# The attention block of a four-block graph network on one core: dense products moved from float32 to split pairs in the rounded float32 format

### What does this kernel compute?

```python
def _L3_gnn_ref(x, edge_index, ...):            # N, H, D, C, L = 625, 8, 64, 512, 2
    enc = x
    for l in range(L):
        q = (x @ Wq[l] + bq[l]).reshape(N, H, D)   # and k, v likewise
        a = (q[dst] * k[src]).sum(-1) * scale
        e = jnp.exp(a - segment_max(a, dst)[dst])
        alpha = e / (segment_sum(e, dst)[dst] + 1e-16)
        agg = segment_sum(alpha[:, :, None] * v[src], dst).reshape(N, C)
        x = agg + (x @ Ws[l] + bs[l]) + enc
    x = layer_norm(x, ln_g, ln_b)
    x = jax.nn.relu(x @ W1 + b1) @ W2 + b2 + x
    x = layer_norm(x, ln_g, ln_b)
    return x + enc
```

### What was edited?

Each float32 operand of the block's dense products is written as an upper part in the rounded float32 format (`hi`) and a rest (`lo`). Projections and MLP products become three matmuls (hi x hi, hi x lo, lo x hi). For the scores, the two parts of q for a head lie on the two halves of the partitions, against k's hi (both halves) and then k's lo; for the values the two parts lie side by side in the columns and meet the hi and the lo of the transposed probabilities. Those are two matmuls per half of 314 columns. The two result halves of a head are added by a float32 matmul against a "fold" matrix, 64 columns wide, which takes the place of the transposes of the pairs of heads. ScalarE writes the hi parts and VectorE the lo parts, GpSimd the lo parts of the MLP weights. Loads are issued one weight at a time and earlier, the layer loop is unrolled, VectorE's maximum is taken with its sign and scale already applied, and its list now has, per step, the mask of two steps on and then the rest of this step's transposed probabilities.

```diff
+        w3_raw = [place("wq_raw", [P, KD, D], F32, xT_at), in_arena("wk_raw", 25216, [P, KD, D], F32),
+                 in_arena("wv_raw", 29312, [P, KD, D], F32)]
+        w3_raw.append(w3_raw[1])
+        w3_lo = [place("wq_lo", [P, KD, D], FR, xT_at), in_arena("wk_lo", 25216, [P, KD, D]),
+                in_arena("wv_lo", 29312, [P, KD, D])]
+        w3_lo.append(w3_lo[1])
+        w3_hi = [in_arena("wq_hi", 15072, [P, KD, D]), in_arena("wk_hi", 27264, [P, KD, D]),
+                in_arena("wv_hi", 31360, [P, KD, D])]
+        w3_hi.append(w3_hi[1])
...
+            for n, (lo, raw, hi) in enumerate(((mlp1_lo, mlp1_raw, mlp1_hi), (mlp2_lo, mlp2_raw, mlp2_hi))):
+                for k in range(hi.shape[1]):
+                    pool.wait_ge(mlp_hi_out, n * KD + k + 1)
+                    g.tensor_tensor(lo[:, k, :], raw[:, k, :], hi[:, k, :].bitcast(F32), ALU.subtract
+                                    ).then_inc(mlp_lo_out[n], 1)
...
+            sp.wait_ge(msg_ready, done(CH + AHEAD - 1))
+            sp.wait_ge(h_ready, 1)
+            sp.wait_ge(xt_psum, 2 * NT + 1)
+            load_w(0, 0)
+            load_columns(0)
+            load_bias_rows(0)
+            sp.dma_start(mb1_c[:, :], p3["b1"]).then_inc(l3_rows, 16)
             sp.wait_ge(back_psum, NT)
+            load_w(0, 1)
+            load_w(0, 2)
+            sp.wait_ge(proj, KD)
+            load_w(1, 0)
+            sp.wait_ge(proj, 2 * KD)
+            load_w(0, 3)
+            sp.wait_ge(qk_hi_out, 2 * KD)
+            sp.wait_ge(qk_lo_out, 2 * KD)
+            load_columns(1)
+            sp.wait_ge(vs_out, 2 * NT)
+            load_bias_rows(1)
+            sp.wait_ge(mixed_part, STEPS)
+            load_w(1, 1)
+            load_w(1, 2)
+            sp.wait_ge(proj, PROJS + KD)
             for to, row in ((mb2_row, p3["b2"]), (ln_g, p3["ln_g"]), (ln_b, p3["ln_b"])):
                 load_rows(sp, to, row, l3_rows, T)
+            sp.wait_ge(proj, PROJS + 2 * KD)
+            load_w(1, 3)
+            sp.wait_ge(score_psum, 2 * STEPS)
+            sp.dma_start(mlp1_raw[:, :, :], p3["W1"]).then_inc(mlp_in[0], 16)
+            sp.dma_start(mlp2_raw[:, :, :], p3["W2"]).then_inc(mlp_in[1], 16)
...
+        def three(out_, a, b, start, stop):
+
+            for n, (i, j) in enumerate(((0, 0), (0, 1), (1, 0))):
+                mm = nc.tensor.matmul(out_, a[i], b[j], start=start and n == 0, stop=stop and n == 2)
+            return mm
...
                 for w in range(2):
                     for m in range(KD):
+                        u = w * KD + m
+                        if u >= 4:
+                            pe.wait_ge(qk_hi_out, l * 2 * KD + u - 3)
+                            pe.wait_ge(qk_lo_out, l * 2 * KD + u - 3)
+                        for k in range(KD):
+                            if m == 0:
+                                pe.wait_ge(w3_lo_out, split_done(l, w, k))
+                            for h in range(2):
+                                mm = three(PS[:, u % 4 * 2 + h, 0:NH],
+                                           [part[w][:, k, m * P:(m + 1) * P] for part in (w3_hi, w3_lo)],
+                                           [part[:, k, h * NH:(h + 1) * NH] for part in (x3_hi, x3_lo)],
+                                           k == 0, k == KD - 1)
+                        mm.then_inc(proj, 1)
...
                 def score(n):
 
                     h, t = divmod(n, NT)
-                    pe.wait_ge(score_out, through(l * STEPS + n - 2))
-                    for at, m in HALVES_B:
-                        mm = t_.matmul(PS[0:T, n % 2 * 2 + at // 512, 0:m], q_t[h % 2][:, h // 2, t * T:(t + 1) * T],
-                                       k_t[:, h // 2, at:at + m], start=True, stop=True)
+                    if n >= 2:
+                        pe.wait_ge(score_out, l * STEPS + n - 1)
+                    for a in range(2):
+                        for part in (k_hi, k_lo):
+                            mm = t_.matmul(PS[0:T, n % 2 * 2 + a, 0:NH], q_s[:, h, t * T:(t + 1) * T],
+                                           part[:, h, a * NH:(a + 1) * NH], start=(part is k_hi), stop=(part is k_lo))
                     mm.then_inc(score_psum, 1)
 
                 def turn(n):
 
-                    pe.wait_ge(probs_out, through(l * STEPS + n))
-                    pe.wait_ge(turn_out, through(l * STEPS + n - 1))
+                    pe.wait_ge(probs_out, l * STEPS + n + 1)
+                    if n >= 1:
+                        pe.wait_ge(turn_hi, l * STEPS + n)
+                        pe.wait_ge(turn_lo, l * STEPS + n)
                     for st in range(NT):
                         mm = t_.transpose(PS[0:T, 4 + st // 4, st % 4 * P:st % 4 * P + T],
                                           probs[:, n % 2, st * T:(st + 1) * T], identT)
@@ -1517,13 +1600,14 @@
 
                     h, st = divmod(n, NT)
                     if st == 0:
-                        pe.wait_ge(turn_out, through(l * STEPS + n + NT - 1))
-                        if h % 2 == 0 and h > 0:
-                            pe.wait_ge(pair_out, l * KD + h // 2)
-                    for at, m in HALVES_B:
-                        mm = t_.matmul(PS[:, 6 + at // 512, 0:m], val[:, st, h * P:(h + 1) * P],
-                                       probs_t[:, h % 2, st * N + at:st * N + at + m],
-                                       start=(h % 2 == 0 and st == 0), stop=(h % 2 == 1 and st == NT - 1))
+                        pe.wait_ge(turn_hi, l * STEPS + (h + 1) * NT)
+                        pe.wait_ge(turn_lo, l * STEPS + (h + 1) * NT)
+                        if h > 0:
+                            pe.wait_ge(mixed_out, l * HEADS + h)
+                    for a in range(2):
+                        for i, part in enumerate(probs_t[h % 2]):
+                            mm = t_.matmul(PS[:, 6 + a, 0:NH], val[:, st, h, :], part[:, st, a * NH:(a + 1) * NH],
+                                           start=(st == 0 and i == 0), stop=(st == NT - 1 and i == 1))
                     mm.then_inc(mixed_part, 1)
...
                 for n in range(STEPS - NT, STEPS):
                     mix(n)
+                pe.wait_ge(score_out, l * STEPS + STEPS)
+                pe.wait_ge(mixed_out, l * HEADS + HEADS)
                 for t in range(NT):
+                    for h in range(HEADS):
+                        mm = t_.matmul(PS[0:T, t, h * HD:(h + 1) * HD], mixed_h[:, h, t * T:(t + 1) * T], fold[:, :],
+                                       start=True, stop=True)
                     mm.then_inc(heads_psum, 1)
...
                 def exponent(n):
+                    act.wait_ge(score_out, l * STEPS + n + 1)
+                    if n >= 2:
+                        act.wait_ge(turn_psum, l * STEPS + n - 1)
+                    a_.activation(probs[:, n % 2, :], scores[:, n % 2, :], ACT.Exp, bias=top[:, n % 4:n % 4 + 1], scale=-1.0,
+                                  accum_out=denom[:, n % NT, n // NT:n // NT + 1]).then_inc(probs_out, 1)
+
+                def keep_hi(n):
+                    act.wait_ge(turn_psum, l * STEPS + n + 1)
                     h, t = divmod(n, NT)
                     if t == 0 and h >= 2:
+                        act.wait_ge(mixed_part, l * STEPS + (h - 1) * NT)
+                    a_.copy(probs_t[h % 2][0][:, :, t * T:(t + 1) * T], turned_probs()).then_inc(turn_hi, 1)
 
                 exponent(0)
                 for n in range(STEPS):
                     if n + 1 < STEPS:
                         exponent(n + 1)
+                    keep_hi(n)
...
+            for k in range(KD):
+                a_.copy(mlp1_hi[:, k, :], mlp1_raw[:, k, :]).then_inc(mlp_hi_out, 1)
+            act.wait_ge(heads_psum, LAYERS * NT)
+            act.wait_ge(mlp_in[1], 16)
+            for k in range(2 * KD):
+                a_.copy(mlp2_hi[:, k, :], mlp2_raw[:, k, :]).then_inc(mlp_hi_out, 1)
...
+                def rest_of_w(w, k=None):
+                    dve.wait_ge(w3_hi_out, split_done(l, w, k or 0))
+                    at = slice(0, KD) if k is None else slice(k, k + 1)
+                    v.tensor_tensor(w3_lo[w][:, at, :], w3_raw[w][:, at, :], w3_hi[w][:, at, :].bitcast(F32),
+                                    ALU.subtract).then_inc(w3_lo_out, 1)
+
+                def rest_of_head(to, hi, psum, bias):
+                    return v.scalar_tensor_tensor(out=in_halves(to), in0=psum, scalar=bias, in1=in_halves(hi).bitcast(F32),
+                                                  op0=ALU.add, op1=ALU.subtract)
+
+                def half_rows(h):
+                    return slice(h * HD, (h + 1) * HD)
+
+                for k in range(KD):
+                    rest_of_w(0, k)
+                dve_x_lo(dve, l)
+                rest_of_w(1)
                 for m in range(KD):
+                    dve.wait_ge(qk_hi_out, l * 2 * KD + m + 1)
+                    for h in range(2):
+                        rows_ = half_rows(h)
```

(241 more changed lines are left out.)

233 lines of the change are left out of this document (100 added, 133 removed).

### Where does the old version spend its time?

The page is one execution under the profiler, slowest core; times in us unless marked ns, Lnnn a source line. Parts: engine busy times, 40 slices in busy tenths (PEclk is TensorE's granted clock), DMA queues, the critical chain, the costliest instruction groups (busy, mean ns, idle before and its releaser), DMA issues.

```text
span 1876.7 us, 24233 instructions
## 1 busy us (share of the span) xinstructions
PE 1538.4 (82%) x6434; PEld 1076.6 (57%) x6434; DVE 897.1 (48%) x1881; ACT 730.0 (39%) x1619; POOL 451.5 (24%) x394
## 2 busy tenths in 40 slices
PE   3468888729999799997399999988498988999594
PEld 3356666518888688885255555565355656466361
DVE  7601111116666766674598888821213331333604
ACT  1123223217777543441266666623213542155210
POOL 6127667730000100000266666610000000000000
PEclk9778999859999899998699999999699998999797
DMA  4465455333000133323376666700302000200000
GB/s 124 157 231 153 145 160 160 108 115 126 0 0 0 43 122 118 115 95 113 108 206 198 199 194 202 198 10 0 117 0 101 1 0 0 89 0 0 1 1 27
DMA packets 76723, 175.35 MB, mean 93 GB/s; under 512 B 14064, under 2 KB 27876, under 8 KB 72333
## 3 DMA queue, kind: packets, MB, share of 16 engines
q1 hardware_dynamic: 52765, 116.04, 18.1%
q0 software_dynamic: 23920, 58.85, 11.7%
HBM read 137.68 MB, written 37.00 MB: 93 GB/s over the span
## 4 chain that ended last, share of the span: by engine, by line
PE 59%; POOL 12%; DMA 8%; DVE 8%; issue 7%; SPq 3%; ACT 2%; DVEq 0%; ACTq 0%; POOLq 0%; PEldq 0%
POOL sorted_rows L489 11%; PE PS L627 10%; PE PS L568 7%; PE PS L1524 4%; PE PS L1503 4%; PE PS L1478 4%; PE PS L1489 4%; PE PS L561 4%; DMA arena<-x_plus_b_e,xT 3%; PE PS L1512 3%; PE PS L1185 3%; PE PS L1190 2%; PE PS L1252 2%; PE PS L1562 2%; PE PS L1555 2%
## 5 line engine op out<-in xcount | busy, mean ns | idle before, releaser
L1134 POOL DMA_INDIRECT arena<-x_plus_b_e,xT x203 | 201.4, 992 | 379.1 <-DMA xT<-sorted_rows 290.3
L489 POOL DMA_INDIRECT sorted_rows<-annex,pairs x160 | 199.8, 1249 | 99.7 <-issue 99.7
L540 PE MATMUL PS<-mat_hi,x_hi 128*125 128x512 f32 x340 | 145.3, 427 | 76.9 <-ACT annex L659 44.4
L1338 DVE TENSOR_TENSOR arena<-PS,arena 128x512 f32<-128x512 f32 x203 | 140.1, 690 | 35.4 <-PE PS L1177 13.2
L561 PE MATMUL PS<-hot_src,hot_dst 128*125 128x512 f32 (+1 forms) x400 | 101.7, 335 | 56.7 <-DVE hot_src L869 56.7
L540 PE MATMUL PS<-mat_lo,x_hi 128*125 128x512 f32 x340 | 142.6, 419 | 0.0
L540 PE MATMUL PS<-mat_hi,x_lo 128*125 128x512 f32 x340 | 141.6, 416 | 0.0
L1588 ACT ACTIVATE arena<-arena 125x625 f32<-125x625 f32 x80 | 65.4, 817 | 178.9 <-DVE arena L1676 178.9
L1672 DVE CUSTOM_DVE_ANT_0 arena<-PS,pairs 125x625 f32<-125x625 f32 x80 | 64.6, 808 | 142.3 <-PE PS L1503 141.9
L540 PEld LDWEIGHTS PS<-mat_hi,x_hi 128*125 128x125 f32 x340 | 68.0, 200 | 102.0 <-ACT annex L659 51.1
L1176 PE MATMUL PS<-w_e_hi,attr_t 128*128 128x512 f32 x203 | 123.4, 608 | 0.0
(11 more groups left out here) (225 smaller groups left out, 3105.3 us busy)
## 6 DMA issues: line engine op xcount, KB each, us to landing
x_times_w<-annex SPq DMA_DIRECT2D x17, 1250.0 KB
arena<-x_times_w SPq DMA_DIRECT2D x17, 1250.0 KB
wadj<-in_L_W_rel SPq DMA_DIRECT2D x8, 1024.0 KB, 16.5
arena<-in_L_W_rel SPq DMA_DIRECT2D x8, 1024.0 KB, 16.5
annex<-in_L_W SPq DMA_DIRECT2D x4, 2048.0 KB, 9.9
sorted_rows<-wadj SPq DMA_DIRECT2D x16, 442.0 KB, 6.6
xT<-sorted_rows SPq DMA_DIRECT2D x103, 68.0 KB
annex<-sorted_rows SPq DMA_DIRECT2D x5, 1360.0 KB, 5.9
```

The source lines that it names most:

```text
L489: g.indirect_dma_start(out=table, out_offset=bass.IndirectOffsetOnAxis(ap=pos_i[:, c:c + 1], axis=0), in_=rows[:, c, :], in_offset=None).t ...
L540: mm = nc.tensor.matmul(PS[0:T, bank_of(j, t), :], a[:, at:at + T], b[:, k, :], start=(k == 0 and n == 0), stop=(k == KD - 1 and n == 2))
L1134: g.indirect_dma_start(out=x_src[:, j, :], out_offset=None, in_=xb_rows, in_offset=bass.IndirectOffsetOnAxis(ap=row_buf[:, j, SRCI:SRCI + ...
L1338: v.tensor_tensor(msg_in[:, j % 4, :], PS[:, edge_bank(j), :], x_src[:, j, :], ALU.add).then_inc(msg_sum, 1)
```

### How fast was the old version?

| | |
|---|---|
| median of three runs | 1892.39 us (1889.78 to 1893.02) |
| the profiled execution: device span | 1876.7 us |
| TensorE matmul busy (PE) | 1538.4 us, 82% |
| TensorE weight load busy (PEld) | 1076.6 us, 57% |
| VectorE busy (DVE) | 897.1 us, 48% |
| ScalarE busy (ACT) | 730.0 us, 39% |
| GpSimd busy (POOL) | 451.5 us, 24% |
| share of TensorE in the chain of work that ended last | 59% |

### What was predicted before the run?

TensorE was taken to lead nearly throughout the last block. Savings and give-backs of about -47 us and +80 us for the attention steps gave +33, plus a few for narrow matmuls: 1930 us, range 1885 to 2000.

### Faster or slower?

The edit cost 4.2% of the run time.

The changed kernel takes 1971.47 us (median of four, 1966.18 to 1976.27) against 1892.7 us: 1.042 times the kernel before, 95% interval 1.039 to 1.046, or 79 us more. The prediction said 38 us more.

The account below looks back on a forecast made before the run.

Parts of the forecast that it names:

- serial ring: Attention steps: transposes, value product, scores, mask, lo part and handovers follow serially, 4.0 us a step; +80 us for two layers.
- the price of the clock: Attention steps, upward risk outside the sum: TensorE half busy, at half clock near 5.9 us a step; kernel could pass 2000 us.
- narrow matmuls: Matmuls too narrow to reach their column rate: a few us added to the sum of +33 us.
- looser ring: Attention steps, strongest rival: only transposes, hi copy and lo part follow each other, 2.7 us; about 1830 us; faster 0.13.
- Projections: Last block's projections: cheaper TensorE products lose about 8 us each, 32 us for both layers.
- MLP: Last block's two MLP products: cheaper on TensorE, together about 15 us less.
- Ahead of the MLP: Before the MLP: extra splits and biases give back some 9 us.
- Loading ahead: Start of the last block: loading Wq ahead saves about 9 us.

### Why was the prediction right in direction and too small?

The forecast was 38 us more, and 79 came. Its mechanism, a serial ring through the attention steps, was right. What failed is the price of the clock: TensorE at half clock for part of the steps stood at nothing in the sum and cost 44 us. The savings in projections and MLP were also forecast 20 us too large, of which a lump of some 5 us for narrow matmuls gave back a part. The ring itself was priced 24 us too high, and this hid some of the rest: errors of opposite sign brought the number nearer than its terms were. The terms as measured add up to 78 us (100.2 for the steps, -20.5, -6.6, -11.0 and +15.6 for the others below), beside the 79 of the medians.

The main cause of the slower time is the order of work in the attention steps, and this is shown. ScalarE writes the upper part of each step's transposed probabilities (the hi copy) and VectorE then the rest (the lo part). VectorE's list has the mask of step n+2 ahead of the lo part of step n; the scores for that mask stand on TensorE behind step n's transposes and a value product; and the next transposes wait for the lo part, because all steps transpose into the same two PSUM banks. So each step became one serial ring of 3.68 us where the kernel before took about 3.1 us a step. With the scores put one step earlier on TensorE and nothing else changed, the kernel took 1839.39 us instead of 1971.47; with the lo part and the hi copy put ahead of mask and exponent instead, 1837.39 us. Both are 0.97 times the kernel before, so the change as a whole pays once the ring is broken. The forecast had named such a looser ring as its main rival and priced it at about 1830 us; the order that was written doesn't have it, but the reordered ones do. What a second pair of banks for the transposes would do wasn't tried. The Trainium skill, "PSUM — Partial Sum Buffer", section "Engine vs sequencer instructions", says that the queues of ScalarE, VectorE and GpSimd are strict first-in-first-out and that matmuls keep program order. By that rule an instruction at the head of a list holds back a later one that is ready, and the traces agree: in the changed kernel a hi copy ended at 1440.15 us and its lo part began at 1441.36, after the mask that began at 1440.63; with the list swapped it begins 0.02 us after the hi copy.

Point by point:

- **The ring: right, priced too high.** The forecast put a full-clock turn at 4.0 us; it took 3.68, since handovers and the accumulator read added about 0.1 us and not 0.5. The forecast of 163 us for a layer's steps at full clock compares with 151.7 and 152.0 us in the kernel with the idle time filled. So this term was too high, +80 us forecast for two layers against +56 (303.7 less 247.5).
- **The clock: the step that failed.** Half clock was named only as a way upwards and had no place in the sum. In the kernel before, TensorE was busy 116 of 122 us in layer 0's steps at a clock of 1.00. In the changed kernel it was busy 105 of 175 us and its granted clock was 0.76 there, with stretches of 5.20 us a turn at half clock between stretches of 3.68. With six matmuls added to each step the clock was 0.99 and the two layers' steps took 44 us less (347.7 to 303.7), the whole kernel 52 us less. The steps thus cost 100 us, 56 by the ring and 44 by the clock, not 80. The forecast's 5.9 us for a turn at half clock was too high; it measured 5.20. And it came in part of the steps only: by the chain of waits, 10 of layer 0's 39 turns took 5.2 us, 3 early ones without a value product 4.15 instead of 3.09, and 5 lay between, together 23 of the 24 us that layer 0 lost. The Trainium skill, "TensorE: Matmul & The Clock Gate", section "What's actually happening", says that the gate has two levels, 1.2 and 2.4 GHz, and is set by how busy the engine has been of late. The traces agree: the five transposes of a step mostly take 0.78 or 1.38 us, and filling the idle time brings the full level back.
- **Projections: right sign, too large.** 32 us less were forecast, 20.5 came (140.3 to 119.8). A 314-column matmul with weights of its own followed the last after 0.145 us, not 0.135, and a 512-column one after 0.23, not 0.213. At 0.145 and 0.23 us, 192 and 120 matmuls would need 55.4 us a layer instead of 59.9. Of the rest, some 1.8 us lie at the start, where the granted clock was 0.74 in one stretch of 4 us and 0.83 in the next, and 2.1 us are a wait for the lo part of the last weight. The chain to that wait runs over VectorE: sixteen lo parts of k of 0.87 us on 64 partitions, since each head's rows are written twice. A pass over as many columns on 128 partitions (line 1885) took 0.87 us too.
- **MLP: too large.** 15 us less were forecast, 6.6 came (69.2 to 62.6). The two products took 29.67 us for 192 matmuls and 29.61 for 120. Besides the longer distances, each began at about half clock (0.50 from 1876 to 1880 us, 0.57 from 1911 to 1915), which by the distances of 0.145 and 0.23 us cost near 2 us each, an estimate; and between them TensorE waited 3.3 us for the hidden rows' lo part, where the kernel before had a gap of 0.6.
- **Ahead of the MLP: too small.** About 9 us more were forecast, 15.6 came. The traces show it in three parts. Up to the layer norm it is 6.2 us, mostly that the fold products of the last layer took 14.83 us at half clock where layer 0's took 8.93. In the layer norm it is 4.1 us: VectorE's passes with two inputs, and one short pass, slowed while GpSimd subtracted the MLP weights. From there to the first MLP matmul it is 5.3 us: two additions of biases and a doubling, 7.1 us on VectorE, now stand ahead of the lo parts of x, where the kernel before ran them beside the first product. Changed kernel, last value product to the MLP (mean ns after the comma):

```profile
L1866 DVE TENSOR_TENSOR xN<-xN,rest 125x512 f32<-125x512 f32 x5 | 6.9, 1405 | 0.0
L979 DVE SCALAR_TENSOR_TENSOR xN<-xN,mv,xT 125x512 f32<-125x512 f32 x5 | 6.5, 1359 | 0.0
...
L987 DVE SCALAR_TENSOR_TENSOR xN<-xN,rstd,xT 125x512 f32<-125x512 f32 x5 | 3.4, 748 | 0.0
```

  The same two passes took 692 and 743 ns in the kernel before, 6.5 us less in all. They lie where GpSimd is at work (1833.8 to 1843.5 and 1849.2 to 1860.8 us), all but one: the pass of line 1866 at 1845.75, in GpSimd's pause, took 0.68 us, those at 1839.04 and 1842.39 2.25 and 1.66. Line 987, after GpSimd's work, keeps its 748 ns. Beside that work passes with one input in that memory kept their time (statistics of 512 columns 680 ns, before 681; the scaling out of PSUM, line 1860, 692), but a pass of 5 columns (line 975) took 1201 ns instead of 172. The Trainium skill, "GPSIMD Engine Reference", section "Specifications", says that GpSimd shares its interfaces to SBUF, the on-chip memory meant here, with VectorE and that instructions with two inputs from that memory contend; the trace agrees for these passes. No run isolates what this cost the kernel.
- **Loading ahead: right.** From the end of the edge block to the first projection 11 us were saved, 9 forecast. In the profiled spans that is hidden by 12 us that arose ahead of the block, in parts without a change.

### What carries over to other kernels?

When an engine's list gets a new piece, follow one turn of the loop through every in-order list: a ready piece behind a waiting one, and a single buffer at the end, make a ring whose length is the sum of all engines' pieces. Then moving one instruction ahead by a step can be worth more than the whole change: here 132 us. And where TensorE idles for a good part of each short turn (here it was busy 105 of 175 us), price its matmuls at half clock for part of the time, whenever they lie on the ring.

### What was not expected of the hardware?

- 480 matmuls of 512 columns added to two layers made a kernel faster, 1971.47 to 1919.73 us, because TensorE's granted clock rose from 0.76 to 0.99 in the steps.
- Within the changed kernel, with the same loop, stretches of 3.68 us and of 5.20 us a turn followed one another. With the scores one step earlier the settled steps ran at full clock throughout, with TensorE busy 62 of 79 us; only the layer's ends were slow. What decides when it falls inside such a loop wasn't tested.
- VectorE passes of 512 columns with both inputs in SBUF took 1405 ns instead of 692 while GpSimd subtracted tensors, and those with one input from that memory kept their time.
